# Two counters instead of one for the products du x B, without the wait for the neighbouring pair

## The chip, the cores and the metric

One Trainium2 chip, eight cores, one launch of the same program on each. A core works on two of the sixteen sequences and exchanges nothing with the others. The metric is the device time of the slowest core in microseconds (us), as the median of several runs.

## What is computed

The reference is a stack of four residual blocks, each closed by a layer norm over the 256 channels, on sixteen sequences of 256 tokens:

```
x = layernorm(x + selective_scan_block(x))      # this is where the change is
x = layernorm(x + ffn_with_ternary_weights(x))  # silu(up) * gate, weights rounded to -s, 0, s
x = layernorm(x + sliding_window_attention(x))  # 16 heads of 16, window 64
x = layernorm(x + ffn(x))
```

The first block, cut to what matters, with 16 states n for each channel d:

```
x_dbl = x @ x_proj_w.T;  delta_r, B, C = split(x_dbl, [128, 16, 16])
delta = softplus(delta_r @ dt_proj_w.T + dt_proj_b);  A = -exp(A_log)
dA  = exp(delta[..., None] * A)
dBu = (delta * u)[..., None] * B[:, :, None, :]
h_t = dA_t * h_{t-1} + dBu_t                     # scan over the tokens
y_t = sum_n h_t[:, n] * C_t[n];  y = y + u * D
```

## The kernel before

A core holds its two sequences j = 0 and 1. Channels lie on the 128 partitions in two halves (DH = 2), tokens along the free dimension (T = 256). The 16 states are worked on in NP = 8 pairs; a piece of work is named by sequence and kind, for example 1.dbu.6 is the product du x B of pair 6 of the second sequence. One pair is a tile of 128 x 1024 values (two states, two halves, 256 tokens), and its way is this:

- **dA** (L742, ScalarE): exp(delta * A) of one state into one of three PSUM banks.
- **dbu** (L486, DVE or POOL): the product du x B of a pair into one of four state slots (three in `hs`, the fourth is `th2`, which the profile calls `th`). A slot is free once `sum` of the pair four in front has read it (`ys`).
- **state** (L873, DVE): one scan per state, in place in the slot; it needs dA of its state and dbu of its pair.
- **prod** (L495, POOL, twice DVE): the slot times C, in place. C is loaded into four slots, `cs` and parts of `gate2` ("gate").
- **sum** (L1066, PE): turns the slot and adds it up in a PSUM bank, y for the first norm.

B comes in two ways. For POOL's products SyncE loads two rows of B, spread over the partitions, from a scratch in DRAM into one of two slots `bs` (L643); these pairs are B_LOADED. For DVE's products PE spreads the rows into PSUM bank 4 (L1090), one pair at a time; these are B_SPREAD. So DVE's dbu reads one operand from SBUF and one from PSUM, POOL's dbu reads both from SBUF, and prod (on either engine) reads both from SBUF.

The order of the work on each engine is written out by hand in ORDER_TEXT (L45 to L139). A piece waits on counting semaphores for what it needs, and an engine executes its list strictly in order. Around the change the lists read:

- DVE: delta, 0.dbu.0, scan 0, 0.dbu.1, scans 1 to 3, 0.dbu.3, scans 4 to 6, 0.dbu.4, ... ; in the second sequence 0, 2, 4 and 6 are DVE's: ... scan 11, gates of the first FFN, 1.dbu.6, 1.prod.5, scan 12, more of the FFN, scan 13, the last h_lo, scans 14 and 15, the down results.
- POOL: 0.dbu.2, 0.prod.0, prod.1, prod.2, 0.dbu.5, prod.3, prod.4, 1.delta, prod.5, prod.6, 1.dbu.1, prod.7, 1.prod.0, 1.dbu.3, the first norm's rstd, 1.prod.1, prod.2, 1.dbu.5, ..., h_lo (pair 1), 1.dbu.7, h_lo (pair 2), 1.prod.6, prod.7.
- PE: ..., 0.sum.6, scales.1, 1.spread.2, scales.2, 0.sum.7, ...; scales.n adds up the sizes of weight n, which ScalarE makes (L504) as soon as its transfer has landed.
- SyncE: rows of B and C and the raw weights in one list (L124 area of ORDER_TEXT, issued in L610 to L648); the transfer of raw w_down stands behind 0.C.7, which waits for 0.prod.3.

All sixteen dbu, on both engines, count up one semaphore `dBu_made` (L335, `Signal` with 8 per sequence). For its value to mean "all pairs up to here are done", each dbu first waits until the pair in front is done (L475, L476), whichever engine it is on:

```
bd.wait(eng, j, 2)
if j or n:
    dbu.wait(eng, j, n)
if g >= STATES:
    ys.wait(eng, (g - STATES) // NP, (g - STATES) % NP + 1)
```

Behind it, the first norm takes statistics (L884), adds epsilon on DVE (L896, a tensor_scalar of 128 x 2), and POOL raises to the power -0.5 (L688). h_lo is the low part of the hidden values (L527), on POOL for pairs 0 to 2 and on DVE for pair 3; PE's down matmuls (L1138) await it.

Of the kernel before, what the change touches and what calls it, by code (L numbers as in the profile page):

```python
# [7 lines left out]
ALU = mybir.AluOpType  # L8
# [3 lines left out]
P = 128  # L12
D = 256
DH = D // P
T = 256
# [3 lines left out]
NP = NS // 2  # L19
# [135 lines left out]
SLOTS_B, SLOTS_C = 2, 4  # L155
STATES = 4
B_LOADED = [(j, *n) for j, _, kind, *n in ORDERS["pool"] if kind == "dbu"]
B_SPREAD = [(j, n) for j in range(2) for n in range(NP) if (j, n) not in B_LOADED]
# [16 lines left out]
def build(nc, xT, params, xprojT, dtT, wupT, wgateT, wdownT, wqkvT, woutT, wgT2, wuT2, wdT2, out):  # L175
    SEQS = xT.shape[1] // T

    scratch = nc.dram_tensor("bc_rows", [SEQS, 2 * NS, T], F32, kind="Internal").ap()
    with ExitStack() as ctx:
# [114 lines left out]
        def sem(name):  # L294
            return ctx.enter_context(nc.semaphore(name))

        def sig(name, per):
            return Signal(sem(name), per)
# [33 lines left out]
                      (("B", SLOTS_B), ("C", SLOTS_C)))  # L332
        s_spread = sem("B_spread")
        exa = sig("dA_made", NS)
        dbu = sig("dBu_made", NP)  # L335
        scn = sig("scanned", NS)
        ch = sig("C_applied", NP)
        ys = sig("y_summed", NP)
# [37 lines left out]
        def freed(kind, *at):  # L376

            if kind == "sum":
                return xn[0], 1
            if kind == "scales":  # L380
                return Signal(s_scale, 0), SCALE_STEPS * at[0] + 1
            if kind == "xproj":
                return drc, 1
            if kind == "bcproj":
                return bch, 1
            if kind == "dtproj":
                return zp, 1
            if kind == "b_turn":
                return btc, 1
            if kind == "turn":  # L390
                return xl[at[0]], 1
            if kind == "ffn":
                return (mmd if at[0] else hd)[at[0]], at[1] + 1
            if kind == "down":
                return rr[(1, 3)[at[0]]], at[1] + 1
            if kind == "out_proj":
                return rr[2], 1
            if kind == "score":
                return ex, 3 * at[0] + at[1] + 1
            if kind == "ptrans":  # L400
                return (ptd, at[0] + 1) if at[1] == 1 else (pta, 2 * at[0] + 1 + at[1] // 2)
            return {"q": (qc, 1), "k": (kc, 1), "v": (vz, 2), "rd": (rdc, at[0] + 1 if at else 0),
                    "pv": (ot, at[0] + 1 if at else 0)}[kind]

        def norm_part(k, tile=None):

            return (k, k, slice(0, TT)) if tile is None else (k, k + tile, slice(tile, tile + 1))
# [5 lines left out]
        def holders(number):  # L413

            return [p for p in ORDERS["pe"] if BANK_OF[p] == number]

        def await_bank(number, *piece):

            held = holders(number)
            at = held.index(piece)  # L420
            if at:
                j, _, *before = held[at - 1]
                signal, count = freed(*before)
                signal.wait(nc.tensor, j, count)
            elif number in BANKS_DA:
                scn.wait(nc.tensor, SEQS - 1, NS)
            elif number == BANK_B:
                dbu.wait(nc.tensor, SEQS - 1, NP)

        def take(j, stage, *piece):  # L430

# [15 lines left out]
        def shared(which, eng, j, stage, kind, *at):  # L447
# [23 lines left out]
            elif kind == "dbu":  # L471

                n, g = at[0], j * NP + at[0]
                bd.wait(eng, j, 2)
                if j or n:  # L475
                    dbu.wait(eng, j, n)  # L476
                if g >= STATES:
                    ys.wait(eng, (g - STATES) // NP, (g - STATES) % NP + 1)
                if which == "dve":
                    eng.wait_ge(s_spread, B_SPREAD.index((j, n)) + 1)  # L480
                    rows = b_ps
                else:
                    k = B_LOADED.index((j, n))
                    eng.wait_ge(b_in[k % SLOTS_B], 16 * (k // SLOTS_B + 1))
                    rows = bs[k % SLOTS_B][:]
                eng.tensor_tensor(hs_slots[g % STATES], du[j][:].unsqueeze(1).broadcast_to([P, 2, DH, T]),  # L486
                                  rows.unsqueeze(2).broadcast_to([P, 2, DH, T]), ALU.mult).then_inc(dbu.sem, 1)
            elif kind == "prod":

                n, g = at[0], j * NP + at[0]  # L490
# [7 lines left out]
            elif kind == "sizes":  # L498

                n = at[0]  # L500
# [39 lines left out]
            elif kind == "high2":  # L540

                n = at[0]
# [8 lines left out]
            elif kind == "low2":  # L551

                n = at[0]
# [40 lines left out]
        @block.sync  # L594
        def _(sp_):
            def load(dst, src, lot):
                sp_.dma_start(dst, src).then_inc(s_load[lot], 16)

            def rows_of(j):
                sp_.dma_start(x_ch[j][:], xT[:, j * T:(j + 1) * T].rearrange("(k p) t -> p k t", p=P)  # L600
                              ).then_inc(x_in[j], 16)

            rows_of(0)
            load(w_xp[:], xprojT.rearrange("(k p) e -> p k e", p=P), 0)
            load(w_dt[:], dtT, 1)
            load(par[:], params, 2)
            rows_of(1)
            weights = ((qkv_raw, wqkvT), (w_out, woutT), (w2_raw[0], wgT2), (w2_raw[1], wuT2), (w2_raw[2], wdT2))

            def piece(j, kind, *at):  # L610
                if kind == "raw":

                    n = at[0]
                    w, rows = ((wupT, DH), (wgateT, DH), (wdownT, EK))[n]
                    sp_.dma_start(w_raw[:, n, :].rearrange("p (k e) -> p k e", k=rows),
                                  w.rearrange("(k p) e -> p k e", p=P)).then_inc(s_raw[n], 16)
                elif kind == "weight":
                    n = at[0]
                    dst, w = weights[n]
                    load(dst[:], w.rearrange("(k p) e -> p k e", p=P), 4 if n == 0 else 3)  # L620
                elif kind == "rows":

                    bch.wait(sp_, j, 1)
                    sp_.dma_start(scratch[j], bc_rows[j]).then_inc(s_rows[j], 16)
                elif kind in ("B", "C"):

                    n = at[0]
                    sp_.wait_ge(s_rows[j], 16)
                    if kind == "C":
                        k = j * NP + n  # L630
                        slot, loaded, row = cs[k % SLOTS_C], c_in[k % SLOTS_C], NS
                        if k >= SLOTS_C:
                            ch.wait(sp_, (k - SLOTS_C) // NP, (k - SLOTS_C) % NP + 1)
                    else:
                        k = B_LOADED.index((j, n))
                        slot, loaded, row = bs[k % SLOTS_B], b_in[k % SLOTS_B], 0
                        if k >= SLOTS_B:
                            before, unit = B_LOADED[k - SLOTS_B]
                            dbu.wait(sp_, before, unit + 1)
                        if k == 1:  # L640
                            drm.wait(sp_, SEQS - 1, 1)
                            bcm.wait(sp_, SEQS - 1, 1)
                    sp_.dma_start(slot[:], scratch[j, row + 2 * n:row + 2 * n + 2].partition_broadcast(P)  # L643
                                  ).then_inc(loaded, 16)
                elif kind == "store":
                    t = at[0]
                    xn[3 + t].wait(sp_, j, 1)
                    sp_.dma_start(out[j * T + t * P:j * T + (t + 1) * P, :], x_tok[j][:, t]).then_inc(odma.sem, 16)  # L648

            pieces("sp", sp_, piece)  # L650
            odma.wait(sp_, SEQS - 1, 16 * TT)

# [181 lines left out]
        def _(dve):  # L834
# [16 lines left out]
            def piece(j, kind, *at):  # L851
                if kind == "scales":

                    n = at[0]
# [12 lines left out]
                elif kind == "state":  # L867

                    i, g = at[0], j * NP + at[0] // 2
                    dbu.wait(dve, j, i // 2 + 1)  # L870
                    exa.wait(dve, j, i + 1)
                    flat = hs_slots[g % STATES][:, i % 2].rearrange("p h t -> p (h t)")
                    dve.tensor_tensor_scan(flat, dA[(j * NS + i) % len(dA)].rearrange("p h t -> p (h t)"), flat, 0.0,  # L873
# [1 line left out]
                elif kind == "norm":  # L875


                    k, i, tiles = norm_part(*at)
# [7 lines left out]
                elif kind == "aggr":  # L886
                    k, i, tiles = norm_part(*at)
# [5 lines left out]
                elif kind == "eps":  # L893
                    k, i, tiles = norm_part(*at)
# [3 lines left out]
                elif kind == "apply":  # L898
                    k, i, tiles = norm_part(*at)
# [5 lines left out]
                elif kind == "turn":  # L905
                    k = at[0]
# [26 lines left out]
                elif kind == "down":  # L933

                    f, t = at
                    k = (1, 3)[f]
# [16 lines left out]
                elif kind == "q":  # L953
                    qh.wait(dve, j, 1)
                    for half in range(2):
                        rows = slice(64 * half, 64 * half + 64)
# [12 lines left out]
                elif kind == "score":  # L969
# [3 lines left out]
                    q, h0, n, wid = (0, 0, HU, P) if b == 0 else (1, 2 * b - 2, 2, WIN)  # L973
# [35 lines left out]
        def _(pe):  # L1009
# [29 lines left out]
            def piece(j, kind, *at):  # L1039
# [13 lines left out]
                elif kind == "sum":  # L1053

                    n = at[0]
# [23 lines left out]
                elif kind == "spread":  # L1079

                    n = at[0]
                    k = B_SPREAD.index((j, n))
                    btc.wait(pe, j, 1)
                    if k:
                        before, unit = B_SPREAD[k - 1]
                        dbu.wait(pe, before, unit + 1)
                    for m in range(2):
                        for t in range(TT):
                            row = b_tok[:, j, t, 2 * n + m:2 * n + m + 1].broadcast_to([P, P])
# [2 lines left out]
                elif kind == "scales":  # L1092

                    n = at[0]
# [4 lines left out]
                elif kind == "turn":  # L1099
                    k = at[0]  # L1100
# [23 lines left out]
                elif kind == "down":  # L1124
# [4 lines left out]
                    rows = slice(t * P, (t + 1) * P)  # L1129
# [22 lines left out]
                elif kind == "v":  # L1152
                    pb = take(j, "B", kind)
                    for t in range(TT):
                        rows = slice(t * P, (t + 1) * P)
# [4 lines left out]
                elif kind == "score":  # L1160
# [6 lines left out]
                    if b == 0:  # L1167
                        q0, k_, m_, n, wid = 0, Kx[:, u % 2, :, 0:P], mask0, HU, P
                    else:
                        q0, k_, m_, n, wid = P, Kx[:, u % 2, 2 * b - 2:2 * b, T - WIN:T], mask1, 2, WIN  # L1170
# [89 lines left out]
```

## Time and profile before

| | us |
|---|---|
| median of 3 runs | 186.37 |
| lowest, highest | 185.87, 186.62 |
| profiled execution, its own time | 185.79 |
| profiled execution, span of its slowest core (core 4) | 184.1 |
| spans of the other cores | 181.0 to 183.7 |

Busy in the span: PE 153.7 us (83%), DVE 143.6 (78%), ScalarE (ACT) 124.9 (68%), POOL 96.1 (52%). The span runs from the first to the last instruction of a core; the execution's own time has the 1.7 us around it. An "L" number is the line of the kernel; times in a timeline are from the start of the span. A view by core gives the TensorE clock that was granted, in parts of full speed: 1.00 is 2.4 GHz and 0.50 is 1.2 GHz. Names such as `hs` stand for all buffers of that name; `th` is both the fourth state slot and a tile of the FFN. The ends of matmuls are modelled.

### The profile page before, as it was taken

How to read it: one execution, taken by the hardware profiler on the slowest of the kernel's cores; microseconds unless marked ns; L12 is line 12 of the kernel's file. 1: busy time of each engine (PE TensorE's matmuls, PEld its weight loads, DVE VectorE, ACT ScalarE, POOL GpSimd, SP SyncE). 2: the span in 40 equal slices, each digit the busy share in tenths (PEclk: the TensorE clock that was granted, in tenths of full speed). 3: DMA queues.
4: the chain of work that ended last, by engine and by line, in shares of the span. 5: the costliest groups of instructions: out<-in, count | busy, mean ns of one | idle time of the engine just before them, and what ended most of it. 6: DMA issues, size and time to landing. Idle time of an engine off the chain costs nothing.

```text
span 184.1 us, 3315 instructions; the slowest of 8 cores (181.0 to 184.1 us)
## 1 busy us (share of the span) xinstructions
PE 153.7 (83%) x1122; PEld 132.3 (72%) x1122; DVE 143.6 (78%) x276; ACT 124.9 (68%) x323; POOL 96.1 (52%) x73
## 2 busy tenths in 40 slices
PE   7775376856959598866999999999999999999990
PEld 2334255635949597756997888877869989999990
DVE  0159999997798899978689889897896727478973
ACT  2179689996978889405889989999996642553100
POOL 7302999999899698971078400218910092200031
PEclk9999957655587969997999999999999999999999
DMA  5379959799523279800000000000000000000011
GB/s 112 78 131 146 291 81 275 191 191 294 213 84 91 84 154 334 309 0 4 0 0 2 5 0 0 4 0 0 4 2 0 4 2 0 4 0 0 4 51 63
DMA packets 8672, 14.74 MB, mean 80 GB/s; under 512 B 784, under 2 KB 4560, under 8 KB 8656
## 3 DMA queue, kind: packets, MB, share of 16 engines
q1 hardware_dynamic: 8656, 14.54, 29.6%
q8 instruction: 9, 0.15, 0.3%
q14 instruction: 7, 0.06, 0.1%
HBM read 13.94 MB, written 0.59 MB: 79 GB/s over the span
## 4 chain that ended last, share of the span: by engine, by line
PE 57%; POOL 19%; issue 9%; DVE 8%; ACT 5%; POOLq 1%; DVEq 0%; ACTq 0%
PE ps L1036 27%; POOL hs L495 10%; PE ps L1138 8%; PE ps L1185 6%; PE ps L1210 3%; PE ps L1172 3%; POOL th L495 3%; PE ps L1174 3%; PE ps L1173 3%; PE ps L1013 2%; ACT ps L742 2%; PE ps L1105 1%; POOL hs L486 1%; POOL rstd L688 1%; DVE hs L486 1%
## 5 line engine op out<-in xcount | busy, mean ns | idle before, releaser
L742 ACT ACTIVATE ps<-delta,A_neg 128x255 f32<-128x255 f32 x64 | 27.1, 462 | 3.8 <-DVE hs L873 3.0
L873 DVE TENSOR_TENSOR_SCAN hs<-ps,hs 128x512 f32<-128x512 f32 x24 | 28.3, 1208 | 1.3 <-POOL hs L486 1.3
L1066 PE MATMUL ps<-ident,hs 128*128 128x128 f32 x96 | 19.1, 364 | 8.0 <-POOL hs L495 7.7
L813 ACT ACTIVATE P<-ps,nb 128x128 f32<-128x128 f32 (+1 forms) x64 | 24.5, 411 | 1.2 <-DVE nb L976 1.0
L688 POOL TENSOR_TENSOR rstd<-var_eps,half_neg 128x2 f32<-128x2 f32 (+1 forms) x10 | 6.4, 636 | 33.0 <-DVE var_eps L896 32.7
L1066 PEld LDWEIGHTS ps<-ident,hs 128*128 128x128 f32 x96 | 15.8, 191 | 10.7 <-POOL hs L495 10.3
L538 POOL TENSOR_TENSOR Kx<-k_parts,head 128x1024 fp32r<-128x1024 f32 x6 | 11.4, 1895 | 19.6 <-DVE k_parts L948 15.0
L924 DVE SCALAR_TENSOR_TENSOR th<-th,ps 128x256 f32<-128x256 f32 x32 | 12.9, 414 | 9.1 <-ACT gate L771 7.6
L495 POOL TENSOR_TENSOR hs<-hs,cs 128x1024 f32<-128x1024 f32 x7 | 16.5, 2363 | 0.5 <-DVE hs L873 0.3
L976 DVE TENSOR_REDUCE nb<-ps 128x2 f32<-128x384 f32 (+1 forms) x24 | 13.9, 595 | 2.3 <-PE ps L1174 2.3
L486 POOL TENSOR_TENSOR hs<-du,bs 128x1024 f32<-128x1024 f32 x4 | 9.5, 2372 | 11.0 <-DVE hs L486 11.0
L813 ACT ACTIVATION_READ_ACCUMULATOR P<-ps,nb 128x1 f32 x64 | 14.3, 224 | 0.0
L1138 PE MATMUL ps<-w_down,h_lo 128*128 128x256 f32 x48 | 12.8, 292 | 1.5 <-DVE hid L931 1.4
L769 ACT ACTIVATE th<-ps 128x256 f32<-128x256 f32 x16 | 6.1, 383 | 11.6 <-PE ps L1036 10.5
L1185 PE MATMUL ps<-ident,P 128*128 128x128 f32 x96 | 13.2, 275 | 0.5 <-ACT PT L823 0.3
L1138 PE MATMUL ps<-w_down,h_hi 128*128 128x256 f32 x48 | 12.3, 281 | 0.0
L1185 PEld LDWEIGHTS ps<-ident,P 128*128 128x128 f32 x96 | 10.9, 141 | 1.7 <-issue 1.3
L1036 PE MATMUL ps<-x_lo,w_up 128*128 128x256 f32 x32 | 9.9, 327 | 1.9 <-DVE hid L931 1.9
L1172 PE MATMUL ps<-Kx,q_lo 128*128 128x384 f32 (+1 forms) x24 | 10.8, 450 | 0.0
L1090 PE MATMUL ps<-ident,b_tok 128*128 128x128 f32 x40 | 7.8, 328 | 3.4 <-DVE hs L486 2.0
L1138 PEld LDWEIGHTS ps<-w_down,h_lo 128*128 128x128 f32 x48 | 9.0, 189 | 1.9 <-issue 1.6
L495 POOL TENSOR_TENSOR hs<-hs,gate 128x1024 f32<-128x1024 f32 x4 | 10.0, 2490 | 0.7 <-POOL hs L495 0.3
(176 smaller groups left out, 532.2 us busy)
## 6 DMA issues: line engine op xcount, KB each, us to landing
cs<-bc_rows SPq DMA_DIRECT2D x8, 256.0 KB, 6.1
gate<-bc_rows SPq DMA_DIRECT2D x8, 256.0 KB, 6.5
bs<-bc_rows SPq DMA_DIRECT2D x6, 256.0 KB, 6.4
w_raw<-wupT SPq DMA_DIRECT2D x1, 1024.0 KB, 12.0
w_raw<-wgateT SPq DMA_DIRECT2D x1, 1024.0 KB, 7.8
w_raw<-wdownT SPq DMA_DIRECT2D x1, 1024.0 KB, 12.1
w_gate<-wgT SPq DMA_DIRECT2D x1, 1024.0 KB, 10.4
w_up<-wuT SPq DMA_DIRECT2D x1, 1024.0 KB, 12.5
```

What stands on the lines that cost most here:

```text
L486: eng.tensor_tensor(hs_slots[g % STATES], du[j][:].unsqueeze(1).broadcast_to([P, 2, DH, T]), rows.unsqueeze(2).broadcast_to([P, 2, DH, T]) ...
L495: eng.tensor_tensor(hs_slots[g % STATES], hs_slots[g % STATES], cs[g % SLOTS_C][:].unsqueeze(2).broadcast_to([P, 2, DH, T]), ALU.mult).the ...
L742: last = act.activation(dA[g % len(dA)][:, h, 1:], delta[j][:, h, 1:], ACT.Exp, scale=A_neg[:, h, i:i + 1])
L813: last = act.activation(dst, bank(j, "B", kind, u, b)[:, n * wid:(n + 1) * wid], ACT.Exp, bias=nb[:, u % 2, q, h:h + 1], accum_out=den[:, ...
L873: dve.tensor_tensor_scan(flat, dA[(j * NS + i) % len(dA)].rearrange("p h t -> p (h t)"), flat, 0.0, ALU.mult, ALU.add).then_inc(scn.sem, 1)
L924: dve.scalar_tensor_tensor(m, m, 1.0, pb[:, 0:T], ALU.add, ALU.mult).then_inc(mmd[f].sem, 1)
L976: dve.tensor_reduce(nb[:, u % 2, q, h0:h0 + n], bank(j, "B", kind, u, b)[:, :n * wid].rearrange("p (n w) -> p n w", n=n), AX.X, ALU.max, n ...
L1036: last = nc.tensor.matmul(dst, l, r, start=n == 0, stop=n == len(pairs) - 1)
L1066: last = nc.tensor.matmul(y[:, t * D + h * P:t * D + (h + 1) * P], hs_slots[(j * NP + n) % STATES][:, m, h, t * P:(t + 1) * P], ident[:], ...
L1138: last = nc.tensor.matmul(pb[:, 0:D], l, r, start=q == 0 and n == 0, stop=q == EK // 2 - 1 and n == len(terms) - 1)
L1172: nc.tensor.matmul(dst, q_lo[:, u, q0:q0 + P], k_, start=True, stop=False)
L1185: last = nc.tensor.transpose(pb[:, n * P:(n + 1) * P], x, ident[:])
```

## The change

The products signal two semaphores, one for the pairs with loaded rows (POOL's) and one for those with spread rows (DVE's). Each counts its own products in the order of its own engine, so a product no longer waits for the pair in front. Whoever waited for a product (the scans, SyncE before it reloads a slot of B, PE before it spreads the next rows and before it takes bank 4) now waits for its place in the counter of its kind.

```diff
-        dbu = sig("dBu_made", NP)
+        s_dbu_loaded, s_dbu_spread = sem("dBu_of_loaded_made"), sem("dBu_of_spread_made")
+
+        def dbu_made(j, n):
+            if (j, n) in B_LOADED:
+                return s_dbu_loaded, B_LOADED.index((j, n)) + 1
+            return s_dbu_spread, B_SPREAD.index((j, n)) + 1
...
             elif number == BANK_B:
-                dbu.wait(nc.tensor, SEQS - 1, NP)
+                nc.tensor.wait_ge(s_dbu_spread, len(B_SPREAD))
...
                 bd.wait(eng, j, 2)
-                if j or n:
-                    dbu.wait(eng, j, n)
                 if g >= STATES:
...
-                                  rows.unsqueeze(2).broadcast_to([P, 2, DH, T]), ALU.mult).then_inc(dbu.sem, 1)
+                                  rows.unsqueeze(2).broadcast_to([P, 2, DH, T]), ALU.mult).then_inc(dbu_made(j, n)[0], 1)
...
                         if k >= SLOTS_B:
-                            before, unit = B_LOADED[k - SLOTS_B]
-                            dbu.wait(sp_, before, unit + 1)
+                            sp_.wait_ge(s_dbu_loaded, k - SLOTS_B + 1)
...
-                    dbu.wait(dve, j, i // 2 + 1)
+                    dve.wait_ge(*dbu_made(j, i // 2))
...
                     if k:
-                        before, unit = B_SPREAD[k - 1]
-                        dbu.wait(pe, before, unit + 1)
+                        pe.wait_ge(s_dbu_spread, k)
```

## Rows read from the trace of the kernel before

**Rows 1.** The page of core 4: busy times, and the chain by engine.
```profile
PE 153.7 (83%) x1122; PEld 132.3 (72%) x1122; DVE 143.6 (78%) x276; ACT 124.9 (68%) x323; POOL 96.1 (52%) x73
...
PE 57%; POOL 19%; issue 9%; DVE 8%; ACT 5%; POOLq 1%; DVEq 0%; ACTq 0%
```

**Rows 2.** The chain in order of time: start us, us, what.
```profile
17.48 2.37 POOL hs L486
...
49.43 2.36 POOL th L486
...
70.77 1.14 DVE hs L495
...
76.22 2.63 PE ps L1138 x20
```

**Rows 3.** Timeline of POOL: start us, us, line, tiles, count, idle before and releaser.
```profile
17.48 2.37 POOL L486 TENSOR_TENSOR hs<-du,bs 128x1024 f32<-128x1024 f32 x1 [11.05 <-DVE hs L486]
...
24.84 2.36 POOL L495 TENSOR_TENSOR hs<-hs,gate 128x1024 f32<-128x1024 f32 x1 [0.17 <-POOL hs L495]
...
41.77 2.37 POOL L486 TENSOR_TENSOR hs<-du,bs 128x1024 f32<-128x1024 f32 x1
44.08 2.37 POOL L495 TENSOR_TENSOR th<-th,gate 128x1024 f32<-128x1024 f32 x1
...
49.43 2.36 POOL L486 TENSOR_TENSOR th<-du,bs 128x1024 f32<-128x1024 f32 x1 [0.46 <-issue]
...
68.76 1.31 POOL L527 TENSOR_TENSOR h_lo<-hid,h_hi 128x512 fp32r<-128x512 f32 x1
70.90 3.23 POOL L486 TENSOR_TENSOR th<-du,bs 128x1024 f32<-128x1024 f32 x1 [0.83 <-DVE hs L486]
```

**Rows 4.** Timeline of DVE.
```profile
13.74 1.22 DVE L486 TENSOR_TENSOR hs<-du,ps 128x1024 f32<-128x1024 f32 x1
...
16.14 1.20 DVE L486 TENSOR_TENSOR hs<-du,ps 128x1024 f32<-128x1024 f32 x1
17.25 3.45 DVE L873 TENSOR_TENSOR_SCAN hs<-ps,hs 128x512 f32<-128x512 f32 x3
...
21.73 2.33 DVE L873 TENSOR_TENSOR_SCAN hs<-ps,hs 128x512 f32<-128x512 f32 x2
...
44.16 2.34 DVE L873 TENSOR_TENSOR_SCAN hs<-ps,hs 128x512 f32<-128x512 f32 x2 [1.27 <-POOL hs L486]
...
48.88 0.76 DVE L884 BATCH_NORM_STATS2 stats<-ps 128x6 f32<-128x256 f32 x2 [0.89 <-PE ps L1066]
...
50.95 0.87 DVE L896 TENSOR_SCALAR var_eps<-mv 128x2 f32<-128x2 f32 x1
...
70.69 1.21 DVE L495 TENSOR_TENSOR hs<-hs,cs 128x1024 f32<-128x1024 f32 x1
```

**Rows 5.** DMA issue of 0.dbu.2's B rows (8.51): issuer, count, KB, us to landing.
```profile
bs<-bc_rows SPq DMA_DIRECT2D x1, 256.0 KB, 5.2
```

**Rows 6.** Timeline of ScalarE: the sizes of w_down.
```profile
44.38 1.91 ACT L504 ACTIVATE w_down<-w_raw 128x2048 fp32r<-128x2048 f32 x1 [1.62 <-DMA w_raw<-wdownT]
```

**Rows 7.** Timeline of PE: 0.sum.7, 1.sum.5, the first down matmul.
```profile
46.89 1.95 PE L1066 MATMUL ps<-ident,th 128*128 128x128 f32 x8
...
71.96 1.09 PE L1066 MATMUL ps<-ident,hs 128*128 128x128 f32 x8 [0.17 <-DVE hs L495]
74.49 0.36 PE L1138 MATMUL ps<-w_down,h_lo 128*128 128x256 f32 x1 [1.44 <-DVE hid L931]
```

**Rows 8.** Line 896: duration ns min/median/max, first and last start.
```profile
L896 DVE TENSOR_SCALAR var_eps<-mv x10: 144/169/871, 50.9 to 180.7; 128x2 f32<-128x2 f32 x6, 128x1 f32<-128x1 f32 x4
```

**Rows 9.** Windows of core 2 (two) and core 4 (last): busy us of each engine, PEclk, DMA share, GB/s.
```profile
74.00:76.00 2.00, 2.00 (x11) 2.00 (x11) 2.00 (x3) 1.05 (x3) 1.96 (x1) 0.50 0.24 85
76.00:78.00 2.00, 2.00 (x16) 2.00 (x15) 1.26 (x2) 0.00 (x0) 1.83 (x2) 0.76 0.02 5
...
76.00:78.00 2.00, 1.94 (x17) 1.79 (x16) 2.00 (x3) 0.56 (x2) 2.00 (x1) 1.00 0.72 245
```

## The prediction

> **What bounds the kernel now.** I read the page first: TensorE (PE) is busy 83% of the span, but the chain that ended last is PE for 57% and POOL for 19% [rows 1]. The chain in order of time then splits the run: up to about 76 us it runs mostly through POOL and DVE products, behind that through PE without large gaps to the end [rows 2]. So whatever moves the start of PE's last 20 down matmuls of the first FFN (76.22) moves the end of the kernel by the same amount. The timeline of POOL shows when it is idle: it stands still until 17.48, and the releaser is DVE's product 0.dbu.1; from there its work is back to back through 0.prod.7 at 44.08; then 49.43 and, behind another wait of 0.83 for a DVE product (1.dbu.6), 70.90 [rows 3]. The timeline of DVE shows no idle time between 13.74 and 34.5 and two waits behind it: 1.27 before the scan at 44.16 (for POOL's 1.dbu.1) and 0.89 before the statistics at 48.88 (for PE's sum.7) [rows 4].
>
> **What goes.** Sixteen products, fifteen of them with a wait for the product of the pair in front. On DVE, the pair in front is either DVE's own work, ahead in the same queue, or one of POOL's, which DVE's scans await anyway. On POOL two waits are real: before 0.dbu.2 and before 1.dbu.7. Before 0.dbu.5, 1.dbu.1, 1.dbu.3 and 1.dbu.5 POOL was busy, or late for another reason, when DVE's product was done. The users of the counters (scans, PE's spread, SyncE's reload of the B slots, bank 4) wait for the same products as before, or for fewer; none of them stands on the chain. The wait instruction itself is cheap: POOL starts 0.14 behind the end of DVE's product (16.14 + 1.20 = 17.34) with its own slot's wait still to pass [rows 3, 4]. I price fifteen removed waits at nothing, 0.1 at the gap before 49.43 at most.
>
> **First edit, 0.dbu.2.** It needs du, which is there when DVE starts 0.dbu.0 (13.74), and its loaded B rows, issued at 8.51 and landed 5.2 later, at 13.7 [rows 4, 5]. So it can run from 13.8 to 16.2. Its cover is good: even rows landing 2 us later would do. But 0.prod.0 behind it needs scan 1, which ends at 18.47 on a DVE that has no gap to close; prod.0 starts at about 18.6 instead of behind the product's end at 19.85, and prod.1 at 21.1. Next late is scan 5: the two scans from 21.73 end at 24.06, so 0.prod.2 cannot start before 24.2, where it started at 24.84 [rows 3, 4]. Of the 3.7 us by which the product moves, **0.64** is left, and POOL carries it through back-to-back work to 1.dbu.1, which ends at 43.5 instead of 44.14. DVE's scan at 44.16 moves up by the same 0.64, half of its wait.
>
> The next gate is PE's sum.7 at 46.89. It stands behind 0.prod.7 (end 46.45, now 45.8) and, in PE's own order, behind scales.2, which needs ScalarE's sum over w_down. That one starts at 44.38 on the landing of its transfer [rows 3, 6, 7]. SyncE issues this transfer when 0.prod.3 is done, so it leaves 0.64 earlier, as do all transfers issued near it. I take 0.64 here too; bounds: 0 if the landing doesn't move, and 46.89 - 45.86 = 1.03 if it moves up by more, as prod.7 then decides. POOL's 1.dbu.3 (49.43) and DVE's var_eps move with sum.7, so I carry -0.64 to 70 us.
>
> **Second edit, 1.dbu.7.** POOL is done with h_lo at 68.76 + 1.31 = 70.07 and waited for DVE's 1.dbu.6. DVE goes on at 70.69 with 1.prod.5, a product of two SBUF operands (hs and cs), and POOL's dbu.7, issued at 70.90, takes 3.23, where the product before it takes 2.36 [rows 3, 4]. The extra 0.87 reaches to just before prod.5's end: POOL stood still while DVE held something. The opposite order is in the trace as well: DVE's var_eps (128x2) takes 0.87 at 50.95 and 0.17 in its median; it ends at 51.82, and POOL's 1.dbu.3, begun before it, ends at 51.79 [rows 3, 4, 8]. So whoever begins first finishes first, and the other one stands. This agrees with the Trainium skill, SBUF — State Buffer, section "Who interferes with whom": a DVE instruction with two SBUF inputs and a GpSimd one that reads SBUF contend for one read interface, and the issue order decides who blocks; by it the second edit is a loss.
>
> Without the wait for dbu.6, dbu.7 has all that it needs: its state slot was last read by 1.sum.3, a piece that PE has behind it when dbu.6 begins, and its B rows, asked for 12 us earlier, are there. It begins at 70.05, **0.64 ahead of DVE's prod.5** in the same time frame, and holds on for 2.36, to 72.4. Prod.5 then ends 1.2 later, at 73.6 instead of 71.90: **+1.70**. The hand-over rows above show a start 0.13 before the recorded end of the other, so 1.57 is the lower value. The order is safe by 0.6 us, more than any other step here moves one of the two engines against the other. Lower bound for the delay: 0, if two SBUF operands on DVE don't wait as var_eps did. Upper bound: 3.0, if POOL's next instruction (h_lo, 1.3) is let in first as well. I take 1.70, since both orders of one conflict are shown here.
>
> What is behind prod.5: scan 12, two ffn pairs, scan 13, the last h_lo, all on DVE without a gap (75.47), then the 20 down matmuls. Nothing in that stretch waits on another engine for long, so the delay reaches 76.22 in full [rows 2, 4]. POOL's 1.66 gained at dbu.7 is worth nothing: its next products need scans 13 and 15.
>
> **Sum.** -0.64 + 1.70 = **+1.06 us**. On the profiled execution (span 184.1, its time 185.79) that gives 186.85; the median of the three runs is 186.37, 0.58 above the profiled one, and becomes **187.4**. About 0.5% (0.93 us) is what a measurement can tell from no change.
>
> **Rivals.**
> A. The forecast: 187.4 (chance 0.36; the smaller hand-over or a gain of 0.8 would leave it just inside 0.5%, so I count 0.22 of it as slower).
> B. The same, and PE's clock falls in the gap. Prod.5 releases sum.5 on PE (71.96). PE then idles from about 71.8 to 73.6 and again, as now, before the down matmuls (74.49, idle 1.44) [rows 7]. On core 2 the granted clock is 0.50 from 74 to 76 and 0.76 in the next 2 us, and PE does 11 matmuls in 2 us, where core 4 does 17 at 1.00 [rows 9]. Six missing matmuls of 0.12 each are 0.7 per 2 us at half clock; some 3 us of it cost 1.0, little of it hidden: 188.4. The added idle time speaks for it; that core 4 comes through its 1.44 at full clock speaks against it. Chance 0.27.
> C. **Not slower:** the product on DVE does not wait, because its PSUM-free form is not held as var_eps was, or because POOL's dbu.7 comes later than 70.69. Only the gain is left: 185.7; with the best landing 185.3. It decides at the start of prod.5: if that instruction takes 1.2, this is the case. Chance 0.16, of which 0.07 is faster by over 0.5%.
> D. The loss holds, and the w_down transfer lands early enough: -1.03 + 1.70: 187.0. Chance 0.11.
> E. The loss holds and the landing doesn't move at all: 188.1. For it speaks only that no row shows how far a landing follows its issue. Chance 0.07.
> F. The first edit does nothing, as the B rows land behind 16 us, and the rest cancels: near 186.4. Against it the landing at 13.7. Chance 0.03.
>
> **How the numbers follow.** Slower by over 0.5%: 0.22 of A, B 0.27, E 0.07, together 0.56, and 0.57 with the stray double block. Within 0.5%: the other 0.14 of A, 0.09 of C, D 0.11, and F less that stray: 0.35. Faster: 0.08, C's 0.07 and a trace of chance. The range reaches from C's 185.7 to B's 188.4 and leaves out the better half of C and the double block.
>
> **What would show it.** Right: POOL's first product at 13.8 and 0.prod.2 near 24.2; DVE's wait before the scan at 43.5 about 0.6; DVE's 1.prod.5 recorded with about 2.9 us instead of 1.21, while dbu.7 falls from 3.23 to 2.36; the down matmuls starting about 77.3. Wrong: prod.5 at 1.2 beside a running dbu.7 (case C); a sum.7 that starts at the old 46.9 (E) or at 45.9 (D); half clock between 73 and 78 (B).

## The result and the profile after

The changed kernel takes 188.37 us (median of seven runs, 187.89 to 188.63), the kernel before 185.87 beside it (185.65 to 186.62): the ratio is 1.0116, interval 1.0091 to 1.0141, so **1.2% slower, some 2.2 us**; the two medians by themselves lie 2.5 us apart. The forecast was 187.4 with a range of 185.7 to 188.4. The profiled execution took 188.35. In that one the cores of one die were somewhat slower than the others'; an undisturbed profile of the same kernel (the run "again" below) shows the same durations of the products, and falls of the clock in the same two stretches, the first of them on five cores instead of seven.

The page of the slowest core, now core 3, beside [rows 1]: POOL's share of the chain has fallen from 19% to 9%, DVE's has grown from 8% to 14%, and PE's busy time is 2.0 us less.

```profile
PE 151.7 (81%) x1122; PEld 130.9 (70%) x1122; DVE 145.3 (78%) x276; ACT 124.8 (67%) x323; POOL 95.9 (51%) x73
...
PE 60%; DVE 14%; POOL 9%; issue 7%; ACT 7%; POOLq 0%; DVEq 0%
```

The chain in order of time answers to [rows 2]. It begins with DVE's product instead of POOL's, and before the down matmuls it goes through 1.prod.5, 2.16 long where it was 1.14:

```profile
13.86 1.23 DVE hs L490
...
48.36 2.32 POOL th L490
...
69.82 2.16 DVE hs L499
...
75.13 5.52 PE ps L1140 x32
```

POOL's timeline of core 3 (start, us) answers to [rows 3]. Its first product starts at 13.93 instead of 17.48, 0.prod.0 at 18.66, 0.prod.2 at 24.25 instead of 24.84. At the other end 1.dbu.7 follows h_lo without a gap and takes 2.39 instead of 3.23:

```profile
13.93 2.35 POOL L490 TENSOR_TENSOR hs<-du,bs 128x1024 f32<-128x1024 f32 x1 [7.52 <-DVE du L476]
...
18.66 2.35 POOL L499 TENSOR_TENSOR hs<-hs,cs 128x1024 f32<-128x1024 f32 x1 [2.37 <-DVE hs L876]
...
24.25 2.36 POOL L499 TENSOR_TENSOR hs<-hs,gate 128x1024 f32<-128x1024 f32 x1 [0.72 <-DVE hs L876]
...
67.83 1.29 POOL L531 TENSOR_TENSOR h_lo<-hid,h_hi 128x512 fp32r<-128x512 f32 x1
69.06 2.39 POOL L490 TENSOR_TENSOR th<-du,bs 128x1024 f32<-128x1024 f32 x1
71.40 2.27 POOL L531 TENSOR_TENSOR h_lo<-hid,h_hi 128x512 fp32r<-128x512 f32 x1
```

DVE's timeline answers to [rows 4]. The wait before the scans near 44 has halved, 1.27 to 0.62. Then 1.prod.5, which was 1.21 at 70.69, is recorded with 2.80, and its end (72.54) lies 1.1 behind the end of POOL's dbu.7 (71.45):

```profile
43.54 2.34 DVE L876 TENSOR_TENSOR_SCAN hs<-ps,hs 128x512 f32<-128x512 f32 x2 [0.62 <-POOL hs L490]
...
47.29 0.75 DVE L887 BATCH_NORM_STATS2 stats<-ps 128x6 f32<-128x256 f32 x2
...
49.35 1.36 DVE L899 TENSOR_SCALAR var_eps<-mv 128x2 f32<-128x2 f32 x1
...
69.74 2.80 DVE L499 TENSOR_TENSOR hs<-hs,cs 128x1024 f32<-128x1024 f32 x1
72.47 1.21 DVE L876 TENSOR_TENSOR_SCAN hs<-ps,hs 128x512 f32<-128x512 f32 x1
```

The duration of prod.5 is the same on all eight cores (2.78 to 2.80), so this is the order of two instructions and no accident of one core. PE's timeline answers to [rows 7]; what is new in it is the idle time before 1.sum.5, 1.77 for 0.17:

```profile
45.88 1.10 PE L1069 MATMUL ps<-ident,th 128*128 128x128 f32 x8 [0.24 <-POOL th L499]
...
72.60 1.09 PE L1069 MATMUL ps<-ident,hs 128*128 128x128 f32 x8 [1.77 <-DVE hs L499]
75.13 0.55 PE L1140 MATMUL ps<-w_down,h_lo 128*128 128x256 f32 x1 [1.44 <-DVE hid L934]
```

The last row also has a duration of 0.55 where it was 0.36, and the windows of the same core (busy us of PE, PEld, DVE, ACT, POOL, then PEclk, DMA share, GB/s) say why: behind the two idle times the granted clock is 0.50 (1.2 GHz), and PE does 11 matmuls in 2 us, where it did 17 in [rows 9]. At 86 it is at 0.50 again.

```profile
76.00:78.00 2.00, 2.00 (x11) 2.00 (x11) 2.00 (x4) 1.21 (x4) 1.80 (x1) 0.50 0.25 90
78.00:80.00 2.00, 2.00 (x17) 2.00 (x16) 1.37 (x2) 0.00 (x0) 1.83 (x2) 0.88 0.00 0
86.00:88.00 2.00, 1.67 (x8) 1.71 (x9) 1.80 (x4) 1.14 (x1) 0.00 (x0) 0.50 0.04 8
```

**Where the time went.** Every core begins 1.prod.5 at its own time, and everything behind it hangs on it. So I split each span there, into the start of prod.5 and the rest up to the core's last instruction, and read for each core at what times the granted clock fell below 1.00 between 70 and 94 us:

| core | start before | rest before | falls at | start after | rest after | falls at |
|---|---|---|---|---|---|---|
| 0 | 70.41 | 113.3 | 84 to 88 | 67.61 | 114.2 | 72 to 78 |
| 1 | 71.78 | 111.9 | none | 67.93 | 117.0 | 72 to 80, 86 to 90 |
| 2 | 69.17 | 114.1 | 72 to 78, 82 to 88 | 67.46 | 114.1 | 72 to 76 |
| 3 | 69.94 | 113.5 | 84 to 90 | 69.74 | 116.9 | 74 to 80, 84 to 94 |
| 4 | 70.69 | 113.4 | 84 to 90 | 67.84 | 117.1 | 72 to 80, 86 to 90 |
| 5 | 68.63 | 113.4 | 82 to 88 | 68.61 | 113.4 | none |
| 6 | 70.65 | 111.9 | none | 69.26 | 116.8 | 74 to 78, 84 to 92 |
| 7 | 69.09 | 111.9 | none | 69.45 | 117.0 | 72 to 82, 86 to 92 |

Without a fall the rest is 111.9 before and 113.4 after: the held product costs **1.5**. After, this rests on one core, 5, whose clock held; its row of prod.5 and two windows:

```profile
68.61 2.80 DVE L499 TENSOR_TENSOR hs<-hs,cs 128x1024 f32<-128x1024 f32 x1
```

```profile
74.00:76.00 2.00, 2.00 (x15) 1.84 (x16) 2.00 (x3) 2.00 (x5) 0.94 (x1) 1.00 0.81 287
76.00:78.00 2.00, 2.00 (x20) 2.00 (x19) 2.00 (x3) 0.07 (x1) 1.83 (x2) 1.00 0.13 47
```

A late fall alone cost 1.5 before (113.4). After, an early fall costs 0.8 more (114.2), and the early one with the late one 3.5 (116.9). These prices are of this profile and not fixed: core 2 before had both for 2.2 (114.1), with fewer windows at 0.50. On the slowest cores: core 4 before, 70.69 + 113.41 = 184.1; core 3 after, 69.74 + 116.86 = 186.6. That is -0.95 for an earlier start, +1.5 for the held product and, as what is left, +1.95 for the clock, on top of the 1.5 that it already cost core 4 before.

### The profile page after: what moved, and what is told of

Its sections match the earlier page's. It is cut to its first block, busy times and chain, and to the rows that moved or that the text cites. A ratio compares the mean times of both kernels' runs of the same rounds, so it can differ in the third digit from the quotient of the medians.

```text
span 186.6 us, 3303 instructions; the slowest of 8 cores (181.6 to 186.6 us)
## 1 busy us (share of the span) xinstructions
PE 151.7 (81%) x1122; PEld 130.9 (70%) x1122; DVE 145.3 (78%) x276; ACT 124.8 (67%) x323; POOL 95.9 (51%) x73
## 4 chain that ended last, share of the span: by engine, by line
PE 60%; DVE 14%; POOL 9%; issue 7%; ACT 7%; POOLq 0%; DVEq 0%
PE ps L1039 28%; PE ps L1140 9%; PE ps L1187 6%; DVE hs L876 5%; POOL hs L499 4%; PE ps L1212 3%; PE ps L1174 3%; PE ps L1176 3%; PE ps L1175 3%; ACT ps L745 2%; DVE hs L490 2%; PE ps L1016 2%; PE ps L1069 2%; PE ps L1107 2%; POOL rstd L691 1%
## 5 line engine op out<-in xcount | busy, mean ns | idle before, releaser
L1069 PE MATMUL ps<-ident,hs 128*128 128x128 f32 x96 | 15.2, 309 | 9.9 <-POOL hs L499 8.0
L542 POOL TENSOR_TENSOR Kx<-k_parts,head 128x1024 fp32r<-128x1024 f32 x6 | 11.4, 1894 | 19.6 <-DVE k_parts L951 15.0
L1069 PEld LDWEIGHTS ps<-ident,hs 128*128 128x128 f32 x96 | 12.2, 157 | 11.9 <-POOL hs L499 9.9
L927 DVE SCALAR_TENSOR_TENSOR th<-th,ps 128x256 f32<-128x256 f32 x32 | 12.9, 415 | 9.5 <-ACT gate L774 7.6
L1140 PE MATMUL ps<-w_down,h_lo 128*128 128x256 f32 x48 | 14.1, 313 | 1.4 <-DVE hid L934 1.4
L772 ACT ACTIVATE th<-ps 128x256 f32<-128x256 f32 x16 | 6.1, 382 | 11.6 <-PE ps L1039 10.5
L1140 PE MATMUL ps<-w_down,h_hi 128*128 128x256 f32 x48 | 13.5, 301 | 0.0
L1140 PEld LDWEIGHTS ps<-w_down,h_lo 128*128 128x128 f32 x48 | 10.2, 212 | 1.6 <-issue 1.6
## 6 DMA issues: line engine op xcount, KB each, us to landing
w_raw<-wupT SPq DMA_DIRECT2D x1, 1024.0 KB, 11.6
w_raw<-wdownT SPq DMA_DIRECT2D x1, 1024.0 KB, 11.5
```

Of the source, the lines that this page charges most:

```text
L927: dve.scalar_tensor_tensor(m, m, 1.0, pb[:, 0:T], ALU.add, ALU.mult).then_inc(mmd[f].sem, 1)
L1069: last = nc.tensor.matmul(y[:, t * D + h * P:t * D + (h + 1) * P], hs_slots[(j * NP + n) % STATES][:, m, h, t * P:(t + 1) * P], ident[:], ...
L1140: last = nc.tensor.matmul(pb[:, 0:D], l, r, start=q == 0 and n == 0, stop=q == EK // 2 - 1 and n == len(terms) - 1)
```

## Experiments

The first theory: the first edit gains some 0.6 to 1.0, the second loses 1.5 by holding 1.prod.5, and the idle time that this makes on PE costs the rest by the clock. The rivals: the second edit does not lose (the loss is in the counters or the first edit), or it loses by the product alone and the clock is as before. Kernels of one group ran on one chip against the same runs of the kernel before; its medians were 186.15, 187.17 and 186.47 in the three groups, so ratios are compared rather than times.

### First group: each edit taken back, the order, and the gap

**1.dbu.7 waits for 1.dbu.6 again**, all else as changed:

```diff
                 bd.wait(eng, j, 2)
+                if (j, n) == (1, 7):
+                    eng.wait_ge(s_dbu_spread, len(B_SPREAD))
```

> The changed kernel with one of the removed waits back: POOL's 1.dbu.7 again waits for DVE's 1.dbu.6, so DVE's 1.prod.5 begins first. Theory (the loss is that POOL's product holds DVE's): 1.prod.5 is back at 1.2 us, 1.dbu.7 at about 3.2, and the gain of the first edit stays: 0.6 to 1.1 us faster than the kernel before, 184.8 to 185.3 where that one takes 185.9. Rival (the loss has another cause, such as the earlier transfers or the clock in the scan stage): still 1 us or more slower than before, near 188.

185.28 us, ratio 0.9947 (0.9925 to 0.9970): faster than before by 0.5%, 1.0 us, and about 1.7% faster than the change. POOL's timeline and then DVE's, both of core 4: the wait is back, dbu.7 is the one that is held, prod.5 is not.

```profile
70.16 3.22 POOL L492 TENSOR_TENSOR th<-du,bs 128x1024 f32<-128x1024 f32 x1 [0.85 <-POOL h_lo L533]
```

```profile
69.95 1.22 DVE L501 TENSOR_TENSOR hs<-hs,cs 128x1024 f32<-128x1024 f32 x1
```

With prod.5 at 1.22 on all cores, the rest is 111.8 to 111.9 on the three cores without a fall. So the whole loss comes with the second edit; the counters and the other thirteen waits are not in it. Two of the cores with a late fall, 4 and 5, have a rest of 114.2: the late fall alone cost them 2.4 and not 1.5.

**0.dbu.2 waits for 0.dbu.1 again**:

```diff
                 bd.wait(eng, j, 2)
+                if (j, n) == (0, 2):
+                    eng.wait_ge(s_dbu_spread, 2)
```

> The changed kernel with the other effective wait back: POOL's 0.dbu.2 again waits for DVE's 0.dbu.1. Theory: the first edit's gain is gone and the collision stays: 1.prod.5 at about 2.8 us, time 1.6 us over the kernel before plus what the clock takes, 187.5 to 189.3. Rival (the first edit is worth nothing, being lost again before 70 us, or does the harm itself by moving the clock): as the changed kernel, 188.4, or faster than it.

188.55 us, ratio 1.0137 (1.0095 to 1.0179): the loss alone, and hardly told apart from the change's own 1.0116, since the intervals overlap. The trace shows what the first edit had moved: POOL's product is back at 16.96, and DVE's wait before the scan is 1.34 instead of 0.62 (core 7, POOL's timeline, then DVE's).

```profile
16.96 2.36 POOL L492 TENSOR_TENSOR hs<-du,bs 128x1024 f32<-128x1024 f32 x1 [10.54 <-DVE hs L492]
```

```profile
43.64 2.34 DVE L878 TENSOR_TENSOR_SCAN hs<-ps,hs 128x512 f32<-128x512 f32 x2 [1.34 <-POOL hs L492]
```

**1.prod.5 ahead of 1.dbu.6 in DVE's list**, in the changed kernel, so that the product of two SBUF operands would be the first of the two to begin:

```diff
-        0.A.gate.0.4 1.S.state.11 0.A.gate.0.5 1.S.dbu.6 1.S.prod.5 1.S.state.12
+        0.A.gate.0.4 1.S.state.11 0.A.gate.0.5 1.S.prod.5 1.S.dbu.6 1.S.state.12
```

> The changed kernel with no wait back, but DVE's list has 1.prod.5 ahead of 1.dbu.6, so that it begins about 0.6 us before POOL's 1.dbu.7 instead of 0.6 behind its start. Theory (whoever begins first keeps the other one standing): 1.prod.5 takes 1.2 us, dbu.7 on POOL is stretched by some 0.7 to 3.1 instead, time as with the wait back or a little better, 184.6 to 185.3. Rival (two products with both operands in SBUF slow each other whatever the order): 1.prod.5 above 2 us and a time near 188.

187.16 us, ratio 1.0036 (1.0005 to 1.0068): a miss. The order did turn (POOL, then DVE, core 4): POOL's dbu.7 is held, 3.35, and prod.5 takes only 1.59. The 0.37 too much fits POOL's h_lo, which runs until 69.32 when prod.5 begins at 68.82.

```profile
68.06 1.26 POOL L531 TENSOR_TENSOR h_lo<-hid,h_hi 128x512 fp32r<-128x512 f32 x1
69.29 3.35 POOL L490 TENSOR_TENSOR th<-du,bs 128x1024 f32<-128x1024 f32 x1
```

```profile
68.82 1.59 DVE L499 TENSOR_TENSOR hs<-hs,cs 128x1024 f32<-128x1024 f32 x1
70.33 1.21 DVE L490 TENSOR_TENSOR hs<-du,ps 128x1024 f32<-128x1024 f32 x1
```

The expectation forgot what stands on PE: sum.5 now ran a product earlier, PE stood idle longer before the down matmuls (2.33, where it was 1.44; PE's timeline of core 4), and the granted clock fell between 72 and 80 on six of eight cores and again, later, on the same six.

```profile
74.25 0.35 PE L1140 MATMUL ps<-w_down,h_lo 128*128 128x256 f32 x1 [2.33 <-DVE hid L934]
```

The turned order is 0.8% faster than the change, 1.5 us, and still 0.9%, 1.7 us, slower than the kernel with the wait back. Of these 1.7 the 0.37 of prod.5 is a small part; the clock is the difference that the traces show for the rest.

**Eight matmuls on zeros while PE waits for prod.5**, in the changed kernel; they add work to PE and change no value:

```diff
+                    if (j, n) == (1, 5):
+                        pe.wait_ge(s_dbu_spread, len(B_SPREAD))
+                        for _ in range(8):
+                            nc.tensor.matmul(ps[BANK_B][:], warm[:, 0:P], warm[:], start=True, stop=True)
                     ch.wait(pe, j, n + 1)
```

> The changed kernel, and PE does 8 matmuls of zeros (128x512, bf16) into a bank that is free then, while it waits for the held 1.prod.5. Theory (the rest of the loss is PE's clock that falls in this gap on most cores): 1.prod.5 stays at 2.8 us, the granted clock stays at 1.00 through the down matmuls (76 to 79 us), and the time falls from 188.4 by 0.7 to 1.2, to 187.2 to 187.7. Rival (the clock has nothing to do with it, or falls all the same in the next gap of 1.4 us): 188.4.

186.25 us, ratio 1.0006 (0.9982 to 1.0030): about 2 us less than the change, more than expected, with the product still held (2.8). PE's timeline and two windows of core 2: the zero matmuls lie in the gap (seven of the eight are recorded), sum.5 starts behind them at once, and the clock is 1.00 through the down matmuls, on all eight cores between 70 and 80. The later fall is still there on cores 0, 2 and 5.

```profile
69.73 1.67 PE L1069 MATMUL ps<-warm 128*128 128x512 bf16 x7
71.42 1.09 PE L1073 MATMUL ps<-ident,hs 128*128 128x128 f32 x8
```

```profile
76.00:78.00 2.00, 2.00 (x19) 2.00 (x18) 2.00 (x3) 0.03 (x1) 1.83 (x2) 1.00 0.01 2
82.00:84.00 2.00, 0.79 (x4) 0.39 (x4) 1.49 (x7) 1.17 (x2) 0.69 (x1) 0.56 0.00 0
```

So the clock is a part of the loss of its own, and the early gap brings it on.

### Second group: the parts by themselves, and the later fall

**The loss without the first edit and without the early fall**: the wait of 0.dbu.2 put back and the eight zero matmuls.

> The changed kernel with the first edit taken back (0.dbu.2 waits for 0.dbu.1) and PE's clock held by the 8 matmuls of zeros in the gap: what is left against the kernel before is the held product alone. Theory: 1.prod.5 at 2.8 us instead of 1.2, all of the 1.6 us arrives at the end: ratio 1.008 to 1.010 (+1.5 to 1.9 us). Rival (part of the 1.6 us is caught up behind it, and the clock was most of the loss): ratio below 1.005.

187.66 us, ratio 1.0048 (1.0004 to 1.0092): a miss. The ratio lies where the rival had it, below 1.005, with an interval too wide to decide. The trace speaks against the rival's "caught up behind it": on the six cores without a fall the rest is 113.3 to 113.4, against 111.9 before, so all of the 1.5 arrives at the end. And it says that the two were not like for like: the later fall came on two cores (1 and 2), beside five before. A ratio of this kernel therefore holds the product's 1.5 and a later fall that comes or stays out.

**Six zero matmuls before the attention's key products**, where the later fall begins, with 1.dbu.7 waiting again:

```diff
+                        if j == 0:
+                            pe.wait_ge(s_dbu_spread, len(B_SPREAD))
+                            for _ in range(6):
+                                nc.tensor.matmul(ps[BANK_B][:], warm[:, 0:P], warm[:], start=True, stop=True)
                         xl[1].wait(pe, j, 1)
```

> The kernel with the wait before 1.dbu.7 back, and PE does 6 matmuls of zeros (128x512, bf16) while it waits for the second block's x_lo, ahead of the k projection, where before some cores fell to half clock and some did not. Theory (the clock in that gap is worth 1.4 us on the cores that lose it, and the slowest core is one of them): granted clock 1.00 from 82 to 90 us on all cores, 1.0 to 1.5 us faster than without the matmuls: ratio 0.986 to 0.990. Rival (the cores fall all the same, in the gaps before it, or the matmuls delay the projection): ratio as without them, 0.995.

184.07 us, ratio 0.9846 (0.9796 to 0.9895), the expected gain or a little more. But the clock held on four cores only; on 2, 4 and 6 it fell between 78 and 86, on core 1 between 74 and 80. There are thus three places from which it can fall: 1.sum.5, the down matmuls, and the keys.

**var_eps in two instructions of one column**, again with 1.dbu.7 waiting. DVE's var_eps took 0.87 beside a running POOL product in [rows 4] and 1.36 after.

```diff
-                    dve.tensor_scalar(var_eps[:, 4 * j + k, tiles], mv[:, 4 * j + k, tiles, 1], LN_EPS, None, ALU.add
-                                      ).then_inc(st[i].sem, 1)
+                    for t in range(tiles.start, tiles.stop):
+                        last = dve.tensor_scalar(var_eps[:, 4 * j + k, t:t + 1], mv[:, 4 * j + k, t:t + 1, 1], LN_EPS,
+                                                 None, ALU.add)
+                    last.then_inc(st[i].sem, 1)
```

> The kernel with the wait before 1.dbu.7 back, and var_eps of two columns made by two instructions of one column each. Theory (the two-column form takes something that POOL's product holds, the one-column form does not, as the small scale instructions beside running products show): each of the two takes 0.13 to 0.2 us beside POOL's running 1.dbu.3, where the two-column one took 0.4 to 1.4; little of it reaches the end, as the rstd on POOL is behind dbu.3 anyway: 0 to 0.3 us faster, ratio 0.993 to 0.995. Rival (any DVE instruction with its operands in SBUF is held by POOL's product): one of the two takes 0.4 or more.

185.00 us, ratio 0.9879 (0.9825 to 0.9933), below the expected 0.993 to 0.995, with an interval that overlaps that of the kernel without the split. The trace is clear: POOL's product runs from 50.18 to 52.55 on core 5, and the two one-column additions inside it take 0.19 together (POOL's timeline, then DVE's).

```profile
50.18 2.37 POOL L492 TENSOR_TENSOR th<-du,bs 128x1024 f32<-128x1024 f32 x1 [1.46 <-issue]
```

```profile
52.15 0.19 DVE L902 TENSOR_SCALAR var_eps<-mv 128x1 f32<-128x1 f32 x2
```

**The changed kernel once more**, unaltered:

> The changed kernel once more, unaltered, on the same chip as the three above, so that they can be compared with it: ratio 1.010 to 1.014; 1.prod.5 at 2.8 us on every core, and half clock in the down matmuls on most.

188.57 us, ratio 1.0099 (1.0066 to 1.0132). prod.5 takes 2.79 to 2.81 on all cores, and the clock fell between 72 and 82 on cores 1, 2, 4, 5 and 7. So both parts are the change's, and which cores fall is not fixed.

### Third group: the clock held up in all, so that only the products differ

All four have five zero matmuls before 1.sum.7 (ahead of the down matmuls) and six before the keys; `keep_warm(count)` does `count` of them. The one that holds prod.5 has the eight before 1.sum.5 as well, with {5: 8, 7: 5} in the place of {7: 5}.

```diff
+                    if j == 1 and n in {7: 5}:
+                        keep_warm({7: 5}[n])
```

The kernel before:

> The kernel before with both its waits, and PE does matmuls of zeros (128x512, bf16) in two gaps behind the scans: 5 ahead of 1.sum.7, 6 ahead of the k projection. With the clock held from 78 to 90 us on most cores, this is the base against which the next two are read. Theory (the half clock there costs the slowest core 1.4 us): ratio 0.989 to 0.993. Rival (no more than noise): 0.998 or above.

184.97 us, ratio 0.9927 (0.9898 to 0.9957). The changed kernel:

> The changed kernel with matmuls of zeros in three gaps: 8 ahead of 1.sum.5, 5 ahead of 1.sum.7, 6 ahead of the k projection. All clock loss behind the held product is taken away, the held product itself is not. Theory: 1.prod.5 at 2.8 us; against the one with the wait back (warm_wait_last) 1.5 us slower: ratio 0.992 to 0.995. Rival (the held product is caught up when the clock is held): within 0.5 us of warm_wait_last.

184.73 us, ratio 0.9922 (0.9898 to 0.9945). The change with 1.dbu.7 waiting:

> The changed kernel with the wait before 1.dbu.7 back, and the same 5 and 6 matmuls of zeros as in warm_before: against warm_before only the first edit is left, with the clock held. Theory: 0.6 to 1.1 us faster than warm_before: ratio 0.984 to 0.988. Rival (the first edit's gain was the clock's doing): the same as warm_before within 0.3 us.

183.27 us, ratio 0.9831 (0.9798 to 0.9865).

The granted clock is 1.00 from 70 to 92 us on every core of the four (these three and the one below), and now the rests are one number for all eight cores: 113.15 to 113.23 in the changed kernel, 111.6 to 111.8 in the other two. The view by core and DVE's timeline of core 1, changed kernel; 183.0 - 69.84 = 113.2:

```profile
core 1: 183.0 us, clock 0.948
```

```profile
69.84 2.80 DVE L499 TENSOR_TENSOR hs<-hs,cs 128x1024 f32<-128x1024 f32 x1
```

The held product costs 1.5 in the trace and 0.0091 of 186.47, 1.7 us, in the times. The first edit is the step from the kernel before to the last one, 0.0096 or 1.8 us; the ends of the two intervals leave 0.3% to 1.6% for it, and the traces some 0.9 (below). With the clock held, the changed kernel and the kernel before can't be told apart, within the 0.3% of either interval: the first edit's gain pays for the held product, and what made the change slower was the clock. This settles it against both rivals.

**The last one with var_eps split**, the fastest of these versions:

> As warm_wait_last, and var_eps of two columns made by two instructions of one column, which POOL's product does not hold: 0 to 0.4 us faster than warm_wait_last, ratio 0.982 to 0.987. This is the version meant to beat both kernels. Rival (DVE's time saved there is given back at the wait for rstd behind it): equal to warm_wait_last.

182.88 us, ratio 0.9801 (0.9766 to 0.9837), 2% faster than the kernel before. Against 0.9831 the intervals overlap, so the split's own share is not shown by the times.

## Why the prediction was right or wrong

**First edit, the products: right.** POOL's first product 13.93 for 13.8, prod.0 18.66 for 18.6, prod.2 24.25 for 24.2, DVE's wait at the scan 0.62 for "about 0.6", in the other runs with this edit 0.58 to 0.65. So about 0.65 of the 3.6 us was left, by scan 5, as forecast.

**First edit, the gate at sum.7: undersized.** The transfer of w_down does leave with 0.prod.3, as forecast: 0.4 behind its end, at 32.28 on core 4 before and at 31.68 on core 3 after. But its time from issue to landing differs from core to core and run to run, 11.6 to 14.1 before and 11.4 to 12.9 after, so the sizes on ScalarE start between 43.2 and 46.5 on the eight cores before, between 42.2 and 44.4 after. On core 3 it took 11.5, and sum.7 starts at 45.88 behind 0.prod.7: that is case D's sign and not the forecast's. The statistics behind sum.7 start at 48.7 in the mean of the cores and of the four runs without this edit, at 47.9 in that of the ten runs with it: 0.8, between the 0.64 taken and the 1.03 of case D. Between the two slowest cores, prod.5 starts 0.95 earlier.

**Second edit, who holds whom: right.** dbu.7 without its wait begins ahead of prod.5 and takes 2.39 (forecast 2.36), prod.5 2.80 (2.9) on every core. The scan behind prod.5 starts 2.73 behind its start instead of 1.13: 1.60, between the 1.57 and the 1.70 given; the end of the core moves by 1.5. The upper bound of 3.0 did not come about: POOL's next h_lo did not get in first but was itself held, 2.27 for 1.29. This agrees with the Trainium skill, SBUF — State Buffer, section "Who interferes with whom": the order of issue decides who blocks, and both orders are now seen in one place of one kernel, prod.5 at 2.80 in one and dbu.7 at 3.22 in the other.

**The step that failed: choosing case A over case B, that is, putting the clock at nothing in the sum.** "That core 4 comes through its 1.44 at full clock speaks against it" was the argument, and the time was 187.4 for it and 188.4 for B. Core 4's 1.44 was one idle time; the change put a second one of 1.77 ahead of it, with 1.1 of matmuls between, and behind the two the clock fell to 0.50 on seven of eight cores, and on five of eight in the second profile. With the idle time filled and the product still held, it fell on none there, and 2 us came back. The sign named for the down matmuls, "about 77.3", was missed by the same cause. The last part of h_lo, which the thirteenth of them awaited at 76.22 before, is done at 76.70 on core 3, and PE at half clock reaches that matmul only at 77.83, with no wait left; on core 5, whose clock held, it starts at 75.62, 1.1 sooner behind prod.5 (core 3's rows, DVE's timeline, then PE's):

```profile
76.04 0.66 DVE L531 TENSOR_TENSOR h_lo<-hid,h_hi 128x512 fp32r<-128x512 f32 x1
```

```profile
77.83 0.41 PE L1140 MATMUL ps<-w_down,h_lo 128*128 128x256 f32 x1
```

B's price was too small as well. "Six missing matmuls at 0.12" for 3 us is about what the early fall cost (0.8), but a slowest core also has the later fall, which before the change cost 1.5 and after an early fall 2.7 in this profile. The prediction looked at the clock only from 74 to 78 and left the later fall, on five of eight cores before, out of its account. That the time came out at B's 188.4, and so inside the range at all, is then partly luck: -0.95 + 1.5 + 1.95 = +2.5, where B had -0.64 + 1.70 + 1.0 = +2.06, and B added this to 186.37, where the kernel before took 185.87 beside the changed one. The change itself, +1.06 in the forecast, was about 2.2.

**Cases C, E and F** fell with prod.5 at 2.80, with sum.7 at 45.88, and with the first product at 13.93. D had the gate's sign right and its time, 187.0, wrong, for want of the clock.

**Open:** why the later fall, at 84 to 90, comes on some cores and stays out on others in every kernel that does not fill the gap before the keys; the start of prod.5, the length of the idle time and the earlier fall all differ there together. The early fall is no certainty either: core 5 after, and cores 0, 3 and 6 in the second profile, have the same two idle times of 1.76 and 1.44 and keep the clock. And the size of the first edit stands between 0.8 and 1.8 us by its different measures.

## What to carry to other kernels

A wait that looks like mere bookkeeping can be what orders two instructions of DVE and POOL that contend for SBUF reads: before it is dropped, look at which of the two then begins first and which is on the path. A delay of a microsecond in what feeds PE can cost more than itself if PE idles shortly before or after, so price the idle times of a stretch together, at the slowest core. And where an idle time of PE can't be closed, matmuls on zeros in it are worth a try: here they took 1.9% off the changed kernel and 0.7% off the kernel before.

## What the runs showed of the hardware

- A two-column addition on DVE (128 x 2, 0.17 undisturbed) takes up to 1.36 beside a running POOL product in the changed kernel and up to 2.11 in one of the other runs (six zero matmuls before the keys), while two of one column take 0.19 together beside the same product. By the Trainium skill, VectorE: DVE Perf Modes, section "Mode 2×_2P — use both read ports for one tensor", a one-source instruction can take the second read port if its outermost dimension longer than one is even; two columns meet this and one column has no such dimension. The rows agree, 1.36 against 0.19, though none of them shows the mode itself.
- The price of a fall of the clock is not one number. The late one alone cost 1.5 on four cores before and 2.4 on cores 4 and 5 of the kernel with the wait of 1.dbu.7 back; behind an early one it added 2.7 in the changed kernel. Of the late ones alone, the dearer ones are the longer: the granted clock is below 1.00 in four windows of 2 us there, in two or three before.
- With the clock held, the stretch from 1.prod.5 to the end differs by less than 0.1 us between the eight cores (113.15 to 113.23); nearly all the difference between cores that is left arises ahead of it (67.5 to 69.8 us).
